# Attention and quantised feed-forward on 8 cores: GpSimd quantises a weight alone, and the first half of y is made earlier

**Trace summary.** How to read it: one execution, slowest core, us unless ns; L and a number is a source line. 1 busy time by engine, 2 the same in 40 slices (tenths; PEclk the granted TensorE clock), 3 DMA queues, 4 the chain that set the end, 5 groups by cost and what they waited for, 6 DMA issues and landing times.

```text
span 144.8 us, 2069 instructions; the slowest of 8 cores (143.4 to 144.8 us)
## 1 busy us (share of the span) xinstructions
PE 123.7 (85%) x761; PEld 49.0 (34%) x761; DVE 95.4 (66%) x149; ACT 88.8 (61%) x146; POOL 41.1 (28%) x63
## 2 busy tenths in 40 slices
PE   6999999999999999999899899599729806688891
PEld 2243443434323332333332353233413202144450
DVE  4112669767658766399979968754169799559912
ACT  0031479618748549486879867676492999838130
POOL 8000000000699300150089970100010500698000
PEclk9999999999999999999999999999999965899999
DMA  5699999999786000000000000000000000000011
GB/s 134 166 323 313 304 329 325 326 275 288 174 302 226 5 0 0 0 0 7 0 0 0 5 6 1 0 5 0 0 0 0 0 2 0 2 0 0 5 72 72
DMA packets 4796, 13.28 MB, mean 92 GB/s; under 512 B 673, under 2 KB 689, under 8 KB 4018
## 3 DMA queue, kind: packets, MB, share of 16 engines
q1 hardware_dynamic: 4640, 13.14, 28.9%
q10 hardware_dynamic: 146, 0.00, 0.1%
HBM read 12.59 MB, written 0.52 MB: 91 GB/s over the span
## 4 chain that ended last, share of the span: by engine, by line
PE 58%; DVE 22%; ACT 9%; issue 6%; POOL 3%; DVEq 0%; ACTq 0%; POOLq 0%
PE mx L323 15%; DVE max_cols L627 8%; PE mx L297 6%; PE pv L399 6%; PE ks L285 5%; PE ks L487 3%; PE ks L335 3%; PE mx L456 3%; PE ks L480 2%; DVE k_rows L802 2%; PE ks L456 2%; PE ks L309 2%; PE ks L414 2%; DVE raw L670 2%; DVE hstat L808 2%
## 5 line engine op out<-in xcount | busy, mean ns | idle before, releaser
L627 DVE TENSOR_REDUCE max_cols<-mx 128x2 f32<-128x1024 f32 x32 | 38.5, 1221 | 12.4 <-PE mx L323 12.2
L1054 POOL TENSOR_SCALAR raw<-raw,wstat 128x512 f32<-128x512 f32 x32 | 23.9, 767 | 43.2 <-DVE wstat L658 43.2
L323 PE MATMUL mx<-k_rows,q_rows 32*128 32x512 f32 x128 | 32.7, 637 | 1.5 <-DVE max_cols L627 1.3
L905 ACT ACTIVATE probs<-ks 128x512 f32<-128x512 f32 x44 | 23.9, 597 | 11.2 <-PE ks L335 11.2
L335 PE MATMUL ks<-q_rows,k_rows 32*128 32x512 f32 x88 | 28.3, 638 | 0.0
L399 PE MATMUL pv<-probs,vone 128*32 128x256 f32 x256 | 19.2, 389 | 0.2 <-ACT o_sums L919 0.2
L487 PE MATMUL ks<-zeros 128*128 128x512 bf16 x31 | 11.6, 522 | 6.8 <-ACT k_rows L981 5.6
L885 ACT ACTIVATE spare<-raw 128x1024 bf16<-128x1024 f32 x14 | 14.6, 1049 | 0.0
L323 PEld LDWEIGHTS mx<-k_rows,q_rows 32*128 32x128 f32 x128 | 9.3, 183 | 14.4 <-issue 8.0
L399 PEld LDWEIGHTS pv<-probs,vone 128*32 128x32 f32 x256 | 5.7, 108 | 18.0 <-issue 10.6
L867 ACT ACTIVATE q_rows<-ks,row_consts 128x512 f32<-128x512 f32 x4 | 2.8, 688 | 13.1 <-PE ks L285 13.1
(11 more groups left out here) (155 smaller groups left out, 186.5 us busy)
## 6 DMA issues: line engine op xcount, KB each, us to landing
raw<-w SPq DMA_DIRECT2D x8, 1024.0 KB, 18.1
wqk_in<-wqk SPq DMA_DIRECT2D x4, 256.0 KB, 9.8
g_all<-ln_g SPq DMA_DIRECT2D x1, 1024.0 KB, 18.0
b_all<-ln_b SPq DMA_DIRECT2D x1, 1024.0 KB, 19.8
xs<-x SPq DMA_DIRECT2D x2, 256.0 KB, 5.4
out<-raw SPq DMA_DIRECT2D x2, 256.0 KB, 2.0
wv_in<-wv SPq DMA_DIRECT2D x1, 256.0 KB, 7.0
b_all<-b SPq DMA_DIRECT2D x1, 256.0 KB, 15.1
```

The lines of the kernel that those rows point to most:

```text
L323: mm = pe.matmul(mx[:, bank + b], q_rows[lane(j), g, P * i:P * (i + 1)], k_rows[lane(j), g], start=True, stop=True)
L627: dve.tensor_reduce(cols, mx[:, bank:bank + 2], AX, ALU.max, negate=True).then_inc(mx_read, 1)
L905: act.activation(probs[:, r % ROUNDS, j], ks[:, bank], ACT.Exp).then_inc(ks_read, 1)
L1054: pool.tensor_scalar(piece(i, n, p), piece(i, n, p), wstat[:, i, 2:3], ROUND, ALU.mult, ALU.add).then_inc(w_scaled[i], 1)
```

**Old kernel.**

| | us |
|---|---|
| median of 3 runs | 146.75 (146.74 to 146.78) |
| the profiled execution's own time | 146.9 |
| span in the trace, slowest core (core 1) | 144.8 |
| spans of all cores | 143.4 to 144.8 |
| TensorE matmul busy, core 1 | 123.7 (85%) |
| VectorE busy | 95.4 (66%) |
| ScalarE busy | 88.8 (61%) |
| GpSimd busy | 41.1 (28%) |

**Reference program.**

```python
Q, K, V = (heads(einsum('oc,bct->bto', W, x)) for W in (Wq, Wk, Wv))
att = einsum('bhqd,bhkd->bhqk', Q, K) / sqrt(16) + b[0]
att = softmax(att * m + (1 - m) * -1e30)          # m: mask over the keys
y = channels_first(einsum('bhqk,bhkd->bhqd', att, V))   # (256, 512)

def bitlinear158(x, w, b):                        # over the last axis of x
    x = x * rsqrt(mean(x * x) + 1e-5)
    s = 127 / max(|x|);  xq = clip(round(x * s), -128, 127) / s
    u = 1 / mean(|w|);   wq = clip(round(w * u), -1, 1) / u
    return xq @ wq.T + b

h = gelu(silu(bitlinear158(y, w1, b1)))           # (256, 2048)
h = (h - mean(h)) * rsqrt(var(h) + 1e-5) * ln_g + ln_b
out = x + bitlinear158(h, w2, b2)
```

**Patch.**

- GpSimd makes all of w1 alone, in three steps for each piece of 512 columns (scale and min, max and round, take the rounding constant off), and the first three of the eight halves of w2 in the same way; for the other five it scales and rounds as before, and VectorE clips them, in other places. ScalarE clips nothing any more.
- The scale of w1 is made in slot 0 instead of 2, that of w2 in slot 15 instead of 17.
- The sums of groups 0 and 1 are turned and divided in slots 12 and 18, and y of tile 0 is made in slot 19, through the pair of banks that the max bursts use; VectorE copies y, and takes its largest in slot 20.
- The turns of quantised y and of its scales move one round earlier in the late rounds, and the turn of group 2's sums into round 14. The last group's sums are copied by VectorE and turned ahead of the fourth product of tile 0. The bias product alone waits for the scales.
- Silu of tile 0 runs over pairs of banks. ScalarE takes the squared deviations of tile 1 before the squares of tile 0. VectorE clips one half of w2 before the copy of y's tile 1 and two before the mean of tile 1, where before it clipped two before the mean of tile 0 and one before that of tile 1.
- At the start the mask is spread by a product over 128 rows, of which 127 are cleared, and the ten idle products stand 8 and 2 instead of 5 and 5.

```diff
 Q_SLOT = {9: 3}
 K_SLOT = {3: 2, 11: 3}
 ROW_SLOT = {TILES * g - 2: g for g in range(1, GROUPS - 1)}
-MEAN_SLOT = {2: 0, 17: 1}
-W1_DVE_SLOT = {16: 1, 18: 3, 20: 5, 21: 7}
-W1_ACT_SLOT = {15: 0, 17: 2, 19: 4, 21: 6}
+MEAN_SLOT = {0: 0, 15: 1}
+TURN_SLOT = {12: 0, 18: 1}
+Y_SLOT = {19: 0}
+Y_MAX_SLOT = 20
 W2_ACT_SLOT = {1: 0, 3: 1, 5: 2, 9: 3, 11: 4, 13: 5}
 W2_DVE_SLOT = {8: 6, 12: 7}
 SUMS_SLOT = (9, 17)
     uses += [("max", m) for m in range(TILES, LEAD)]
     for b in range(SLOTS):
         uses.append(("max", b + LEAD))
-        for slots, name in ((K_SLOT, "k"), (ROW_SLOT, "row"), (MEAN_SLOT, "mean")):
+        for slots, name in ((K_SLOT, "k"), (ROW_SLOT, "row"), (MEAN_SLOT, "mean"), (TURN_SLOT, "turn"), (Y_SLOT, "y")):
             if b in slots:
                 uses.append((name, slots[b]))
...
 PIECES = 2
+
+W2_POOL = 3
 TQ = 4
-WARM = 5
+WARM = (8, 2)
...
         f1_bank = [[pairs[1][:, 0], pairs[1][:, 1], pairs[2][:, 0], pairs[2][:, 1]],
                    [pairs[0][:, 0], pairs[0][:, 1], pairs[1][:, 0], pairs[1][:, 1]]]
         single = ks[:, 2]
-        o_turn = single.rearrange("p (k i d e) -> p k i d e", k=TT, i=GH, d=DH)
         y_rows = y_quant_turn = single
-        inv_turn = [bank[0:NPROD, 0:P // 2].bitcast(BF16) for bank in (ks[:, 1], mx[:, first_free + 1])]
+        inv_turn = [bank[0:NPROD, 0:P // 2].bitcast(BF16) for bank in (single, pv)]
         prod = [pv[:], single]
...
                 sp.dma_start(g_all[:], ln_g.partition_broadcast(P)).then_inc(vec_loaded, 16)
                 sp.dma_start(b_all[:], ln_b.partition_broadcast(P)).then_inc(vec_loaded, 16)
                 sp.wait_ge(b1_step, 4)
-                sp.wait_ge(w1_ready_act, WCH)
-                sp.wait_ge(w1_ready_dve, WCH)
+                sp.wait_ge(w_ready[0], 2 * WCH * PIECES)
...
                 def turn_sums(g):
                     pe.wait_ge(o_evac, g + 1)
-                    if g == 0:
+                    if g < 2:
+                        n, bank = max_use("turn", g)
+                        pe.wait_ge(mx_read, n - 1)
+                        turned = mx[:, bank]
+                    else:
+                        pe.wait_ge(*((inv_back, 1), (o_divided, 1))[g - 2])
+                        turned = single
+                    for k in range(TT):
+                        mm = pe.transpose(turned[:, P * k:P * (k + 1)], o_sums[:, g, P * k:P * (k + 1)], ident[:])
+                    mm.then_inc(mx_ready if g < 2 else o_turned, 1)
+
+                def make_y(t):
+
+                    rows = y_rows
+                    if t:
+                        pe.wait_ge(o_divided, 2)
+                    else:
+                        n, bank = max_use("y", 0)
+                        pe.wait_ge(mx_read, max_use("turn", 1)[0] + 1)
+                        pe.wait_ge(mx_read, n - 1)
+                        rows = mx[:, bank]
+                    for k in range(TT):
+                        mm = pe.transpose(rows[:, P * k:P * (k + 1)], y_turned_back[:, k], ident[:])
+                    mm.then_inc(y_made if t else mx_ready, 1)
+
+                def turn_y(t):
+
+                    pe.wait_ge(y_q, t + 1)
+                    if t == 0:
                         pe.wait_ge(row_added, 1)
-                    elif g == 2:
-                        pe.wait_ge(y_back, 1)
-                    else:
-                        pe.wait_ge(o_divided, g)
-                    for k in range(TT):
-                        mm = pe.transpose(single[:, P * k:P * (k + 1)], o_sums[:, g, P * k:P * (k + 1)], ident[:])
-                    mm.then_inc(o_turned, 1)
-
-                def make_y(t):
-
-                    pe.wait_ge(o_divided, 2 * t + 2)
-                    for k in range(TT):
-                        mm = pe.transpose(y_rows[:, P * k:P * (k + 1)], y_turned_back[:, k], ident[:])
-                    mm.then_inc(y_made, 1)
-
-                def turn_y(t):
-
-                    pe.wait_ge(y_q, t + 1)
                     for k in range(TT):
...
                     pe.wait_ge(inv_ready, t + 1)
                     if t == 0:
                         pe.wait_ge(ident_step, 3)
-                    pe.wait_ge(pair_read, (2 * len(LATE) - 2, 2 * len(LATE))[t])
+                    pe.wait_ge(*((y_back, 1), (o_evac, GROUPS))[t])
                     pe.transpose(inv_turn[t], inv_stack[:, t], ident_b[:]).then_inc(inv_turned, 1)
                 def first_product(t, c):
                     pe.wait_ge(y_back, t + 1)
-                    pe.wait_ge(inv_back, t + 1)
                     if t == 0:
                         if c == 0:
-                            pe.wait_ge(w1_ready_act, WCH)
-                            pe.wait_ge(w1_ready_dve, WCH)
-                            pe.wait_ge(b1_spread, 16 * NPROD)
+                            pe.wait_ge(w_ready[0], 2 * WCH * PIECES)
+                            pe.wait_ge(pair_read, 2 * len(LATE) - 2)
                         if c == 2:
                             pe.wait_ge(pair_read, 2 * len(LATE) - 1)
                     else:
                             pe.wait_ge(silu_done, 2)
                     for q in range(TT):
                         pe.matmul(f1_bank[t][c], y_t[:, t, q], w1q[q][:, 512 * c:512 * (c + 1)], start=(q == 0), stop=False)
+                    if c == 0:
+                        pe.wait_ge(inv_back, t + 1)
+                        pe.wait_ge(b1_spread, 16 * NPROD)
                     pe.matmul(f1_bank[t][c], inv_rows[:, t], b1_rows[:, 512 * c:512 * (c + 1)],
                               start=False, stop=True).then_inc(f1_ready, 1)
...
                     if t == 0 and c == 0:
                         pe.wait_ge(o_evac, GROUPS)
                     if t == 0:
-                        pe.wait_ge(w2_ready, 2 * (c + 1))
+                        pe.wait_ge(w_ready[1], PIECES * min(W2_POOL, 2 * (c + 1)))
+                        ge(pe, w2_ready_dve, 2 * (c + 1) - W2_POOL)
                     pe.wait_ge(h_back[t], c + 1)
                     for q in range(FT // TQ * c, FT // TQ * (c + 1)):
...
                         row_out(ROW_SLOT[b])
                     if b in MEAN_SLOT:
                         mean_weight(MEAN_SLOT[b])
+                    if b in TURN_SLOT:
+                        turn_sums(TURN_SLOT[b])
+                    if b in Y_SLOT:
+                        make_y(Y_SLOT[b])
                 for r in LATE:
                     key_round(r)
                     if r == GROUPS * TT - TT - 1:
                         last_row_out()
-                    if r == GROUPS * TT - TT:
-                        turn_sums(0)
-                    if r == GROUPS * TT - TT + 1:
-                        make_y(0)
-                    if r == GROUPS * TT - 1:
+                    if r == GROUPS * TT - 3:
+                        turn_y(0)
+                    if r == GROUPS * TT - 2:
                         turn_inv(0)
                     values(r - 1, 0)
                     values(r - 1, 1)
-                    if r == GROUPS * TT - TT:
-                        turn_sums(1)
-                    if r == GROUPS * TT - TT + 2:
-                        turn_y(0)
-                turn_sums(2)
+                    if r == GROUPS * TT - 2:
+                        turn_sums(2)
                 first_product(0, 0)
                 first_product(0, 1)
                 for part in range(2):
                     values(GROUPS * TT - 1, part)
                 first_product(0, 2)
+                turn_sums(GROUPS - 1)
                 first_product(0, 3)
-                turn_sums(GROUPS - 1)
                 make_y(1)
+                pe.wait_ge(pair_read, 2 * len(LATE))
                 idle(pairs[0][:, 0], 4)
                 turn_y(1)
...
                     dve.wait_ge(mean_step[i], 1)
                     dve.reciprocal(s[:, 2:3], s[:, 1:2]).then_inc(wscale_ready[i], 1)
-                def clip_weight(i, n):
+                def clip_w2(n):
                     c, cols = n // 2, halves_of_chunk(n)
-                    part = w_quant[i][c][:, cols]
-                    dve.wait_ge(w_scaled[i], PIECES * (n + 1))
-                    if i == 0:
-                        ge(dve, w1_ready_act, c)
-                        ge(dve, w1_ready_dve, c)
-                    else:
-                        ge(dve, w2_ready, 2 * c)
-                    dve.tensor_scalar(part, raw[:, i, c, cols], -ROUND, 1.0, ALU.add, ALU.min).then_inc(w_cut[i], 1)
-                    dve.wait_ge(w_cut[i], n + 1 if i else c + 1)
-                    dve.tensor_scalar(part, part, -1.0, None, ALU.max).then_inc((w1_ready_dve, w2_ready)[i], 1)
+                    part = w_quant[1][c][:, cols]
+                    dve.wait_ge(w2_scaled, PIECES * (n - W2_POOL + 1))
+                    dve.wait_ge(w_ready[1], PIECES * min(W2_POOL, 2 * c))
+                    ge(dve, w2_ready_dve, 2 * c - W2_POOL)
+                    dve.tensor_scalar(part, raw[:, 1, c, cols], -ROUND, 1.0, ALU.add, ALU.min).then_inc(w2_cut, 1)
```

(194 more changed lines are left out.)

2 lines of the change are left out of this document (1 added, 1 removed).

**Forecast.** Bound by TensorE through slots and late rounds, VectorE at their end, then from the last y tile one serial chain of ScalarE, GpSimd and VectorE. -0.6 - 2.2 - 0.7 - 2.0 + 4.0 = -1.5 us: 145.2 us, range 143.0 to 147.4.

**Effect.** New time over old: 1.452, so slower.

The changed kernel takes 213.14 us (median, 212.76 to 213.28) against 146.75 us: a ratio of 1.452 (95% interval 1.4495 to 1.4545), 66.4 us more. The prediction had 145.2 us. Some executions fall into a slower state, so the times of the further kernels are the medians of their undisturbed runs, with the ratio to the kernel before on the same chip. The spans of the cores are 207.0 to 211.1 us, with mean granted clocks of 0.806 to 0.828.

What follows compares the result with a forecast made beforehand.

Steps and rivals of the forecast that it cites:

- the price of GpSimd's pieces: GpSimd making w1: 48 pieces, 37 us, started near 34 us, done near 71, before its first product at 96; off the path.
- has room: GpSimd: its scaling pieces take 0.77 us and it sits idle 43.2 us before them, so it can take more work.
- Late rounds: Late rounds lose two turns of sums (0.59 us each), a making of y (about 0.67 us) and waits: 2.2 us off.
- The last sums turned ahead of the fourth product: After the late rounds: turning the last sums ahead of the fourth product hides a divide, 0.7 us off.
- The slots: Slots: VectorE loses four pairs, gains two divides, a copy and a maximum; TensorE gains three turns; 0.6 us off in all.
- From y's tile 1 to its gelu: Layer norm: two clips ahead of tile 0's mean leave, so silu of tile 1 ends 2.0 us earlier, then held by products.
- Tile 1's deviations ahead of tile 0's squares: Layer norm: tile 1's deviations (two of 1.13 us) stand before tile 0's squares, delaying GpSimd's use of their result: 2.3 us on.
- The mean of tile 1 behind two clips: Layer norm: two clips stand before tile 1's mean, where one ended at 121.93 before: 1.7 us on.
- The strongest way to end slower: Slots: turns stall the two-bank rotation as clips did, growing 1.5 us instead of shrinking 0.6: 147.3 us; chance of slower 0.21.

**Why the prediction was wrong.**

**The step that failed: the price of GpSimd's pieces.** The prediction took 0.77 us for each of the 48 pieces that make w1, 37 us in all, done near 71 us and off the path. That 0.77 us was read from a line that multiplies and adds. The change has multiply-min, max-add and a single add, and these took 2.03, 1.96 and 1.53 us on pieces of the same size. So w1 took 85 us and was ready at 119 us of the span. This is the main cause of the measured 213.14 us against 146.75 us, and it is shown: with the three steps put into the pairs multiply-add, multiply-add and min-max, 0.69, 0.62 and 0.62 us a piece, the work, its number of instructions and its places unchanged, the kernel took 147.7 us. A claim that GpSimd "has room" is a product of a count and a price, and the profile before held the price of another operation only.

**How the slow pieces reached the path.** The root of y's tile 0 stood in GpSimd's program behind all of w1 and one half of w2. It ran at 129.6 us, though its input was there some 45 us before. VectorE's scales, TensorE's turn of y in round 13 and, behind it in TensorE's program, the late rounds all waited for it: the stage from the last row maximum to the last exponential took 56.8 us instead of 15.6, 41.2 us more. The kernel also has the quantising of y wait for all of w1, done at 119.1 us, so the half of w2 ahead of the root made 10.6 us of that wait and w1 the rest. Then VectorE's clip of w2 waited 16.3 us for GpSimd and took 5.87 us instead of 0.68 itself, with the copy of the last sums behind it: the stage up to the largest of y's tile 1 took 25.7 us instead of 8.4, 17.4 us more. The slots took 4.2 us more, and the stages behind 4.3 us (1.7 up to the gelu of tile 1, 2.1 and 0.5 behind it). The prediction looked for GpSimd at w1's first product alone, and not at the root behind w1 in its queue.

**Not the new order of turns and rounds.** With the weights quantised as before (GpSimd scaling, ScalarE and VectorE clipping) and everything else of the change in place, the kernel took 149.6 us: 2.9 us more than before, of 66.4. With GpSimd quantising in the fast pairs the whole change costs 1.0 us.

**The terms of the sum, with the slow pieces gone.** In the kernel with the fast pairs, by stages, medians of their lengths on the eight cores:

- Late rounds, predicted 2.2 us shorter: 15.6 us became 13.2, 2.4 us off. Right.
- The last sums turned ahead of the fourth product, predicted 0.7 us off: 8.4 us became 7.0, 1.4 us off. Right in sign, twice the size. What the copies that moved to VectorE add to it wasn't tried apart.
- The slots, predicted 0.6 us shorter: 68.1 us became 70.1, 2.0 us longer. Wrong in sign, and half of it comes from a move for which the sum had no term. Counted from VectorE's first k, no max burst of the median core is late until the one right behind the mean of w1's scale, which now stands in slot 0. The mean takes a turn in the rotation of the bank pair, so TensorE waits 0.99 us for VectorE to have read the burst ahead of it; by slot 4 1.1 us are lost, and they stay lost (TensorE's rows below). At the first turn, in slot 12, 0.6 us are added, and by the last slot the sum is 2.0 us, though four clips have left. This is read from the timelines; no run moves the mean back.
- The start, for which the sum had no term: VectorE's first k came at 10.4 us instead of 12.5. This pays for the longer slots.
- From y's tile 1 to its gelu, predicted 2.0 us shorter: 16.5 us became 17.9, 1.4 us longer. Wrong in sign. ScalarE's wait of 2.91 us for the mean did not go, it fell to 1.72 us, and silu of tile 1 then waited 0.9 us for its first two products and 1.46 us for the next two, where it had waited for none (ScalarE's rows below). A part is GpSimd's adding of b2, 2.7 us, which had moved to where VectorE quantises that tile. With the add moved away the wait for the mean was 0.6 to 0.9 us, the stage took 16.0 us and the kernel 146.5 us, as before the change. The wait of 1.46 us stayed.
- Tile 1's deviations ahead of tile 0's squares, predicted 2.3 us on: 2.1 us in the stage, and with the order turned back a kernel with three multiply-add steps (no clip in them) went from 148.8 to 145.6 us, 2.9 us by the ratios to the kernel before. Right.
- The mean of tile 1 behind two clips, predicted 1.7 us on: ScalarE waited 0.28 us for it. Wrong. The term hung on the gelu of tile 1 coming 2.0 us earlier, which it did in no kernel. With the add moved it came 0.5 us earlier than before the change, and the wait was 0.28 us still; what a gelu earlier by 2.0 us would have met is not shown.

So the predicted -1.5 us is +1.0 us (0.45% to 0.85%) even with quick pieces, and +66.4 us with the pieces of the change. The rows, from the kernel with fast pairs: TensorE around the mean of w1's scale (L387), then ScalarE's wait for the mean of tile 0 and its second silu of tile 1:

```profile
32.99 0.39 PE L387 MATMUL mx<-wsum,ones 128*128 128x8 f32 x2
34.37 0.70 PE L324 MATMUL mx<-k_rows,q_rows 32*128 32x512 f32 x2 [0.99 <-DVE max_cols L641]
```

```profile
109.36 1.15 ACT L1015 ACTIVATE probs<-probs,hstat 128x1024 f32<-128x1024 f32 x1 [1.72 <-DVE hstat L829]
...
116.67 1.11 ACT L1000 ACTIVATE q_rows<-ks,ystat 128x1024 f32<-128x1024 f32 x1 [1.46 <-PE ks L469]
```

**The strongest way to end slower** was named as a stall of the two-bank rotation by the turns in the slots, which would lengthen them by 1.5 us, 147.3 us in all. It missed the cause of the 66 us. With quick pieces the slots did lengthen, by 2.0 us, but the larger part came before any turn.

**What to carry to other kernels.**

Take the price of an instruction from a row with the same engine and the same pair of operations, not from one of the same shape. Where no row has it, the price is open, and the range and the chances have to hold that, above all if the count is high (66 pieces here) and something else stands behind them in the same queue. And when a block of work grows on an engine, follow what its program has behind it: here a 0.6 us root held three engines for 44 us.

**What the runs showed of the hardware.**

GpSimd's tensor_scalar on 128x512 took 0.61 to 0.70 us with the pairs multiply-add and min-max, where VectorE didn't disturb it, and 1.49 to 2.03 us with every other form tried: a single operation 1.49 to 1.56 us, multiply-min, add-min, max-add and add-add 1.92 to 2.03 us. The output type made no difference (0.62 us into f32 and into bf16). The slow forms took nearly the same beside busy and beside idle engines (two multiply-min pieces 3.98 us at 34 us of the span, 4.02 us at 108 us). Single multiply-add pieces went up to 1.12 to 1.22 us where VectorE clipped beside them, and to 1.65 us in the quantising of h, in the kernel before too. The pair, not the operation, decides: padding a single add with "times 1" takes it from 1.5 to 0.6 us. Why is open. The Trainium skill, GPSIMD Engine Reference, section 3.1, has some 768 ns as the best case of a tight loop over 512 elements; the fast pairs took 0.61 to 0.70 us, so here the measurement decides. The Trainium skill, GPSIMD Engine Reference, section 4.1, calls one-input elementwise work on this engine roughly line-rate, in a row that sets it against VectorE. VectorE's own multiply-add of 128x512 took 0.49 us, so the trace agrees roughly for the two fast pairs, and not for the others, where the measurement decides.

GpSimd and VectorE held each other up. Beside GpSimd's two adds of b2 (1.36 us each) VectorE's scaling of three elements a partition took 1.11 us instead of 0.22, and ended as the adds ended. In the changed kernel one clip by VectorE, 0.68 us elsewhere, took 5.87 us beside ten multiply-add pieces of GpSimd that followed each other without a gap. VectorE's timeline there, the clip and its next step:

```profile
153.02 5.87 DVE L681 TENSOR_SCALAR raw<-raw 128x1024 bf16<-128x1024 f32 x1 [16.26 <-POOL raw L1097]
158.93 0.43 DVE L683 TENSOR_SCALAR raw<-raw 128x1024 bf16<-128x1024 bf16 x1
```

The Trainium skill, SBUF — State Buffer, section "SBUF: two separate sides", says that a GpSimd instruction and a VectorE instruction in a two-port mode share a pair of ports, which the one that starts first holds for the whole instruction while the other is blocked. The trace agrees in kind; no run here shows the mode of the clip. In the 5.87 us the clip lost not to one piece but to the whole row of them, up to 158.35 us, where the last ended. It was so in seven of the eight cores (5.37 to 5.87 us); in core 2 the clip took 1.18 us, and the ten pieces together 8.0 us instead of 6.8. What decides between the two is open.

TensorE's granted clock in the products of y's tile 1, a stretch of 2 us of the kernel before (core 1), then of that with fast pairs (core 7), then with the add moved as well (core 3); the clock is the last but two:

```profile
108.00:110.00 2.00, 1.70 (x10) 0.87 (x11) 1.86 (x10) 1.44 (x4) 0.00 (x0) 1.00 0.00 0
...
108.00:110.00 2.00, 1.70 (x5) 0.67 (x6) 1.83 (x7) 0.64 (x1) 0.00 (x0) 0.50 0.00 0
...
108.00:110.00 2.00, 2.00 (x7) 0.60 (x5) 2.00 (x2) 2.00 (x3) 0.82 (x1) 0.74 0.00 0
```

TensorE had idled ahead of them for 2.69 us in the kernel before, 3.02 us with fast pairs and 2.79 us with the add moved, and its clock fell to the lower level (0.50, 1.2 GHz) in all cores of the last two, for 6.8 us and for 3.4 us. In the kernel before it fell there too in some cores (0.57 to 0.67 between 108 and 112 us in five of the eight), after the same 2.69 us, so the idle time is not the whole reason, and which is stays open. Nor did that fall cost anything: the stage from y's largest to the gelu of tile 1 took 16.5 us in all eight cores of the kernel before, with and without it.

An earlier fall did cost. In the changed kernel and in five of the six kernels made from it, one to three of the eight cores had the lower clock from about 23 to 27 us of the span; in the kernel before none had. The four products that make a k ran there in 3.3 to 3.6 us instead of 2.0, and the slots of these cores were 1.5 to 1.8 us longer. In the traced execution with the add moved these were the two slowest cores (144.5 and 144.1 us, the others 141.8 to 143.2). Whether the change's new start (mask, idle products, first k 2.1 us sooner) brings it was not tried.
